# Four residual buffers, sums of the last groups placed tile by tile behind blocks, and the first chunk's blocks an iteration later

## The edit

- The first chunk's blocks are planned to begin one iteration later (iterations 10 to 14 instead of 9 to 14). The two iterations that scatter this chunk run no blocks or fewer than four of them ("not burst"): in those, all of a group's scatters now stand at the head of the next iteration, where before a part stood ahead of the power that the group's RMS scale needs.
- Iteration 32, the first without a graph group, counts twice when a chunk's blocks are divided over iterations: chunk 3's 31 blocks run as 5, 5, 5, 4, 4, 8 instead of 6, 5, 5, 5, 5, 5.
- Groups 18 to 31 are no longer summed two to an iteration behind a chunk's last block's iteration: a tile is summed behind a block, one per block from block 129 (six behind the chunk's last block) and two per block from block 160. 12 tiles are left after the last block (19 before).
- Four residual buffers instead of two. A group's residual is loaded behind the block four before its first sum, as soon as its buffer is free; its store is issued one block after its last sum. In the tail SyncE thus waits for neither at an iteration's border.
- Expert number and "is it new" come in one register load, as a number from 0 to 15, taken apart by a remainder and a comparison.
- The rows of a block in `xs` and `ys` go to partitions two by two, so that a partition's piece is 2 KB long instead of two of 1 KB.
- On VectorE a preceding block's output is now formed ahead of the low part of the current block's gelu instead of behind it.

The diff, without the declarations of buffers and semaphores that only change in number or name:

```diff
@@ -21,7 +21,9 @@
 BS = 256
 SCATTER_GROUPS = 3
 TAIL_BLOCKS = 8
-TAIL_COMBINE = 2
+GATHER_LAG = 6
+RES_AHEAD = 4
+FREE = 2
 
 
 class Plan:
@@ -53,7 +55,8 @@
                 self.scatter[it] = list(range(g0 + k, min(g0 + k + SCATTER_GROUPS, g0 + ng)))
                 it += 1
             free = it
-            self.avail.append(it)
+
+            self.avail.append(it + (c == 0))
 
         self.run, self.it_of = {}, [0] * n
         n, it = 0, 0
@@ -63,29 +66,66 @@
             later = [a for a in self.avail if a > it]
             if it > NG:
                 k = min(left, TAIL_BLOCKS)
+            elif later:
+
+                room = [1 if i < NG else FREE for i in range(it, later[0])]
+                k = -(-left * room[0] // sum(room))
             else:
-                k = -(-left // (later[0] - it)) if later else left
+                k = left
             self.run[it] = list(range(n, n + k))
             for m in range(n, n + k):
                 self.it_of[m] = it
             n, it = n + k, it + 1
 
-        self.combine = {}
-        it = 0
-        for c, (g0, ng, n0, nb) in enumerate(self.chunks):
-            it = max(it, self.it_of[n0 + nb - 1] + 1)
-            g = g0
-            while g < g0 + ng:
-                k = 1 if it <= NG else TAIL_COMBINE
-                self.combine.setdefault(it, [])
-                k = max(0, min(k - len(self.combine[it]), g0 + ng - g))
-                self.combine[it] += list(range(g, g + k))
-                g += k
-                if g < g0 + ng:
-                    it += 1
-        self.iterations = max(self.combine) + 1
-
-        assert [g for i in sorted(self.combine) for g in self.combine[i]] == list(range(NG))
+
+        self.front, self.after, self.rest = {}, {}, []
+
+        self.combine, self.res_first, self.res_after = {}, {}, {}
+        self.store_after, self.store_end = {}, {}
+        last_of = [n0 + nb - 1 for _, _, n0, nb in self.chunks]
+        g = 0
+        for it in range(NG + 1):
+            if g == NG or self.it_of[last_of[self.chunk_of_group[g]]] >= it:
+                continue
+            u = list(range(GB * g, GB * g + GB))
+            self.combine[it] = self.res_first[it] = [g]
+            if it < NG:
+                self.front[it], u = u[:2], u[2:]
+            blocks = self.run[it]
+            for k, n in enumerate(blocks[1:]):
+                now = -(-len(u) // (len(blocks) - 1 - k))
+                self.after[n], u = u[:now], u[now:]
+            self.store_end[it] = [g]
+            g += 1
+        u = GB * g
+        for n in [m for m in range(self.blocks) if self.it_of[m] > NG]:
+
+            rate = 2 if n > last_of[-2] else 1
+            for _ in range(rate):
+                if u < GB * NG and n >= last_of[self.chunk_of_group[u // GB]] + GATHER_LAG:
+                    self.after.setdefault(n, []).append(u)
+                    u += 1
+        self.rest = list(range(u, GB * NG))
+        block_of = {u: n for n in self.after for u in self.after[n]}
+        end = self.blocks - 1
+        loaded_at = 0
+        for h in range(g, NG):
+            first = block_of.get(GB * h, end)
+            self.combine.setdefault(self.it_of[first], []).append(h)
+
+            loaded_at = max(loaded_at, first - RES_AHEAD, *[n for n in self.store_after if h - 4 in self.store_after[n]])
+            if GB * h - 13 in self.rest:
+                loaded_at = None
+            if loaded_at is not None:
+                self.res_after.setdefault(loaded_at, []).append(h)
+            else:
+                loaded_at = end
+            if GB * h + GB - 1 in block_of and block_of[GB * h + GB - 1] < end:
+                self.store_after.setdefault(block_of[GB * h + GB - 1] + 1, []).append(h)
+        self.iterations = it_end = self.it_of[end] + 1
+        stored = [h for n in self.store_after for h in self.store_after[n]]
+        self.store_last = [h for h in range(g, NG) if h not in stored]
+        self.res_last = [h for h in range(g, NG) if h not in [x for n in self.res_after for x in self.res_after[n]]]
 
     def row_of(self, n):
 
@@ -264,11 +304,11 @@
         b2_in = sb("b2_in", [P, 2, D])
         b1_of = sb("b1_of", [P, KC, NBLK])
 
-        late = sb("late", [P, 8192])
+        late = sb("late", [P, 10240])
         xst = late[:, 0:3072].rearrange("p (s b d) -> p s b d", s=3, b=GB)
         yg = late[:, 3072:5120].rearrange("p (s k d) -> p s k d", s=4, k=2)
-        res = late[:, 5120:7168].rearrange("p (s b d) -> p s b d", s=2, b=GB)
-        yb = late[:, 7168:8192].rearrange("p (s t d) -> p s t d", s=2, t=BT)
+        res = late[:, 6144:10240].rearrange("p (s b d) -> p s b d", s=4, b=GB)
+        yb = late[:, 5120:6144].rearrange("p (s t d) -> p s t d", s=2, t=BT)
         W1_stage = late[:, 0:2048].rearrange("p (k h) -> p k h", k=KC)
         W2_stage = late[:, 2048:4096].rearrange("p (j d) -> p j d", j=NJ)
         W1T = late[:, 4096:6144].rearrange("p (j d) -> p j d", j=NJ)
...
@@ -355,7 +395,8 @@
         def block_rows(dram, n):
             c = plan.chunk_of[n]
             k = plan.row_of(n) - plan.chunks[c][2]
-            return dram[c % 2][k * BS:(k + 1) * BS, :].rearrange("(t p) d -> p t d", p=P)
+
+            return dram[c % 2][k * BS:(k + 1) * BS, :].rearrange("(p t) d -> p t d", p=P)
 
         def burst(it):
 
@@ -395,9 +436,9 @@
                 c = plan.chunk_of[n]
                 if n < plan.chunks[c][2] + 2:
                     sp.wait_ge(S["rc"], RC * (c + 1))
-                e = sp.value_load(expert_no[0:1, plan.row_of(n):plan.row_of(n) + 1], min_val=0, max_val=NE - 1)
-                new = sp.value_load(fresh[0:1, plan.row_of(n):plan.row_of(n) + 1], min_val=0, max_val=1)
-                known[n] = e, new
+
+                v = sp.value_load(load_no[0:1, plan.row_of(n):plan.row_of(n) + 1], min_val=0, max_val=2 * NE - 1)
+                known[n] = v % NE, v < NE
 
             def load_first(n):
                 know(n)
@@ -444,6 +485,16 @@
                 m = plan.rows_after(n)
                 if m is not None:
                     load_rows(m)
+
+            def load_res(g):
+                if g >= 4:
+                    sp.wait_ge(S[f"out{g % 4}"], 16 * (g // 4))
+                sp.wait_ge(S["res_out"], 16 * (g + 1))
+                sp.dma_start(res[:, g % 4, :, :], x2_dram[g].rearrange("p (b d) -> p b d", b=GB)).then_inc(S[f"res{g % 4}"], 16)
+
+            def store_group(g):
+                sp.wait_ge(S["sum"], GB * (g + 1))
+                sp.dma_start(out[g * GB:(g + 1) * GB, :, :].rearrange("b n d -> n b d"), res[:, g % 4, :, :]).then_inc(S[f"out{g % 4}"], 16)
 
             load_x(0)
             load_adj(0)
@@ -506,11 +557,8 @@
                     sp.dma_start(xn2_dram[q], xn2[:, :, :].rearrange("p b d -> p (b d)")).then_inc(S["norm_out"], 16)
                     sp.wait_ge(S["res"], GB * (q + 1))
                     sp.dma_start(x2_dram[q], x2[:, :, :].rearrange("p b d -> p (b d)")).then_inc(S["res_out"], 16)
-                for g in plan.at(plan.combine, it):
-                    if g >= 2:
-                        sp.wait_ge(S[f"out{g % 2}"], 16 * (g // 2))
-                    sp.wait_ge(S["res_out"], 16 * (g + 1))
-                    sp.dma_start(res[:, g % 2, :, :], x2_dram[g].rearrange("p (b d) -> p b d", b=GB)).then_inc(S[f"res{g % 2}"], 16)
+                for g in plan.at(plan.res_first, it):
+                    load_res(g)
                 for n in plan.rows_first(it):
                     chunk_rows(n)
                     load_rows(n)
@@ -539,20 +587,27 @@
                     m = plan.first_weights_after(n)
                     if m is not None:
                         load_first(m)
-                    for k in plan.outs_after(n):
-                        after_out(k)
+                    for o in plan.outs_after(n):
+                        after_out(o)
                     m = plan.turned_after(n)
                     if m is not None:
                         after_turn(m)
-                    for k in plan.outs_after(n):
-                        store_block(k)
+                    for o in plan.outs_after(n):
+                        store_block(o)
+                    for g in plan.at(plan.store_after, n):
+                        store_group(g)
+                    for g in plan.at(plan.res_after, n):
+                        load_res(g)
                     if n + 1 in plan.at(plan.run, it):
                         know(plan.first_weights_after(n + 1))
-                for g in plan.at(plan.combine, it):
-                    sp.wait_ge(S["sum"], GB * (g + 1))
-                    sp.dma_start(out[g * GB:(g + 1) * GB, :, :].rearrange("b n d -> n b d"), res[:, g % 2, :, :]).then_inc(S[f"out{g % 2}"], 16)
-            for s in range(2):
-                sp.wait_ge(S[f"out{s}"], 16 * (NG // 2))
+                for g in plan.at(plan.store_end, it):
+                    store_group(g)
+            for g in plan.store_last:
+                store_group(g)
```

(53 more changed lines are left out.)

## What the kernel has to compute

```python
# layernorm without scale; x (128,128,256), adj (128,128,128)
h = layernorm(x)
agg = eps * h + einsum('bnm,bmd->bnd', adj, h)
h = silu(rmsnorm(agg @ W1 + b1, rms_w))          # 256 -> 1024
x = x + h @ W2 + b2                              # 1024 -> 256
t = layernorm(x).reshape(-1, 256)                # 16384 tokens
rw, re = top_k(softmax(t @ router_w.T), 2); rw = rw / rw.sum(-1)
combine = zeros(16384, 8) with rw at re
y = t
for e in range(8):
    y = y + combine[:, e:e+1] * (gelu(t @ w1[e] + b1[e]) @ w2[e] + b2[e])
out = x + y
```

## Where the time went without the edit

| what | value |
|---|---|
| median of 3 runs | 1972.74 us (1971.35 to 1973.35) |
| profiled execution, its own time | 1971.91 us |
| span of its profile | 1970.2 us |
| TensorE (PE) busy | 1695.7 us, 86% |
| VectorE (DVE) busy | 1343.4 us, 68% |
| ScalarE (ACT) busy | 908.8 us, 46% |
| GpSimd (POOL) busy | 751.6 us, 38% |
| DMA packets | 233487, 359.74 MB, mean 183 GB/s |
| matmuls in 1650 to 1700 us | busy 17.84 of 50 us, granted clock 0.70 |
| matmuls in 1850 to 1900 us | busy 34.66 of 50 us, granted clock 0.95, DMA share 0.97 |

### Its profile

The page is one execution under the profiler, slowest core; times in us unless marked ns, Lnnn a source line. Parts: engine busy times, 40 slices in busy tenths (PEclk is TensorE's granted clock), DMA queues, the critical chain, the costliest instruction groups (busy, mean ns, idle before and its releaser), DMA issues. The chain is left out here.

```text
span 1970.2 us, 34308 instructions
## 1 busy us (share of the span) xinstructions
PE 1695.7 (86%) x11751; PEld 1546.5 (78%) x11751; DVE 1343.4 (68%) x2919; ACT 908.8 (46%) x1521; POOL 751.6 (38%) x689
## 2 busy tenths in 40 slices
PE   6998988889999989999989999998999995677870
PEld 5887876689988889888888888888888885577760
DVE  3778778557777777777867777876777775355453
ACT  2544433345555545554444555554555552334430
POOL 2212213741112663221764233376233247472236
PEclk8999999889999999999999999999999997788995
DMA  6446433444344665545656544666554468698886
GB/s 200 141 148 223 142 101 102 152 143 139 119 136 135 212 203 170 178 143 163 208 184 207 164 145 153 205 202 208 190 163 127 145 230 281 210 310 261 274 293 191
DMA packets 233487, 359.74 MB, mean 183 GB/s; under 512 B 20529, under 2 KB 185313, under 8 KB 233185
## 3 DMA queue, kind: packets, MB, share of 16 engines
q1 hardware_dynamic: 208496, 290.37, 44.8%
q0 software_dynamic: 24576, 67.14, 10.2%
q10 hardware_dynamic: 240, 0.03, 0.0%
HBM read 344.88 MB, written 154.14 MB: 253 GB/s over the span
## 5 line engine op out<-in xcount | busy, mean ns | idle before, releaser
L613 POOL DMA_INDIRECT late<-ys,slot x256 | 261.0, 1019 | 191.6 <-issue 87.7
L1195 PE MATMUL O<-W_hi,act_hi 128*128 128x256 f32 x1024 | 303.8, 297 | 26.7 <-DVE act_lo L1024 26.1
L599 POOL DMA_INDIRECT xs<-late,slot x256 | 259.1, 1012 | 121.4 <-issue 74.1
L1024 DVE TENSOR_TENSOR act_lo<-y,act_hi 128x512 fp32r<-128x512 f32 x256 | 233.8, 913 | 86.9 <-ACT act_hi L708 85.0
L1196 PE MATMUL O<-W_lo,act_hi 128*128 128x256 f32 x1024 | 287.9, 281 | 0.0
L1197 PE MATMUL O<-W_hi,act_lo 128*128 128x256 f32 x1024 | 287.8, 281 | 0.0
L702 ACT ACTIVATE y<-y,cols 128x512 f32<-128x512 f32 x256 | 184.4, 720 | 195.2 <-DVE y L1019 193.9
L771 ACT ACTIVATE gelu<-F,b_of 128x256 f32<-128x256 f32 x340 | 142.8, 471 | 268.4 <-PE F L1197 234.4
L1130 DVE TENSOR_TENSOR gelu_lo<-gelu,gelu_hi 128x512 fp32r<-128x512 f32 x170 | 117.5, 691 | 202.7 <-ACT gelu_hi L776 202.6
L1195 PE MATMUL F<-bT_hi,w_in 128*128 128x256 f32 x680 | 217.3, 320 | 40.4 <-DMA w_in<-w1d 39.7
L1195 PE MATMUL A<-agg_hi,W_hi 128*128 128x512 f32 x512 | 212.6, 415 | 22.9 <-DVE y L1019 21.7
(11 more groups left out here) (166 smaller groups left out, 4031.2 us busy)
## 6 DMA issues: line engine op xcount, KB each, us to landing
w_in<-w1d SPq DMA_DIRECT2D x170, 512.0 KB
w_in<-w2d SPq DMA_DIRECT2D x170, 512.0 KB
xb<-xs SPq DMA_DIRECT2D x170, 256.0 KB
ys<-late SPq DMA_DIRECT2D x170, 256.0 KB
b_in<-b2d SPq DMA_DIRECT2D x170, 128.0 KB
x_in<-in_x_dram SPq DMA_DIRECT2D x32, 512.0 KB, 6.1
xn2d<-xn SPq DMA_DIRECT2D x32, 512.0 KB, 3.9
x2d<-x SPq DMA_DIRECT2D x32, 512.0 KB, 3.5
```

What stands on the lines that cost most here:

```text
L599: pool.indirect_dma_start(xs_dram[c % 2], bass.IndirectOffsetOnAxis(ap=slot[:, c % 3, t, k:k + 1], axis=0), xst[:, g % 3, b, :], None).the ...
L613: pool.indirect_dma_start(yg[:, u % 4, k, :], None, ys_dram[c % 2], bass.IndirectOffsetOnAxis(ap=slot[:, c % 3, (g - g0) * GB + b, k:k + 1 ...
L1024: dve.tensor_tensor(act_lo[:, J(g, j) % NA, :], y[:, J(g, j) % NA, :], act_hi[:, J(g, j) % NA, :].bitcast(F32), ALU.subtract).then_inc(S[" ...
L1195: pe.matmul(dst, hi, m_hi, start=start, stop=False, skip_group_check=True)
```

## Measured

New time over old: 0.9831, so faster.

The kernel after takes 1939.42 us in the median of four runs (1936.23 to 1940.68), where the kernel before takes 1972.37 us: a ratio of 0.9831, with a 95% interval of 0.9814 to 0.9848. The profiled execution took 1939.45 us, with a span of 1937.2 us. That is 33 us less, and not the 52 us that were forecast.

The account below looks back on a forecast made before the run. TensorE was taken to set the pace while it has both graph groups and blocks, with the change acting where it waits. The terms summed as -12 -12 -22 -14 +8 = -52 us, giving 1921 us, range 1900 to 1948.

Parts of the forecast that it names:

- four terms: TensorE's waits: first chunk's scatter -12 us, rows before chunk 4's blocks -12, weights behind that -22 (+8 not won), end -14.
- The weights' waits in the tail: Behind chunk 4's first rows, TensorE waits 39.7 us for first and 5.7 for second weights; about 22 us saved.
- the transfers' own limit: Near the end the DMA engines were 97% busy and the transfers stay; 8 us counted as not won.
- a little help: Block rows moving as 2 KB pieces were said to help a little, with no size given.
- The end: Behind the last matmuls, 12 tiles left and residual loads ahead: some 38 us instead of 53, about 14 us saved.
- The first chunk: At its scatter, TensorE's waits of 8.5 us for the diagonal and 7.0 for rows nearly go: about 12 us saved.
- part may come back: GpSimd then has 24 issues in a row, 30 us of an iteration of some 38; no size given for the loss.
- The gap before chunk 4's blocks: TensorE's 23.8 us wait for rows the last scatter releases; three moved blocks at 3.3 to 5 us fill about 12.
- The strongest way to the other side: Gathers hold VectorE and SyncE's loads 1 to 2 us per last block, scatters delay groups: about 1985 us; slower 0.04.
- Its other half: GpSimd's 30 us row of scatters delays the first chunk's groups, helping eat the gain; no size of its own.
- small change: 2 KB pieces to help a little; one register load instead of two, counted within the weights' waits' about 22 us.

## Afterwards

### Why the kernel became faster, and why by 33 us and not by 52

The kernel gained 33 us where 52 were forecast; 1939.4 us still lies in the forecast's range of 1900 to 1948 us. Of its four terms, one came to nothing, one was too large, and two had the right size for reasons that hold only in part.

**The main cause** is the new tail as a whole: the last groups' sums stand tile by tile behind blocks, and four residual buffers let SyncE issue their loads and stores there. With the tail's sums, stores and residual loads put back at the iterations' borders, two residual buffers, and all else of the change kept, the kernel took 1965.2 us, where it took 1939.4 with them and 1972.4 before: 26 of the 33 us. The two profiled executions are 24.4 us apart: 14.4 us behind the last matmul (51.2 against 36.8), 6.9 us between chunk 4's first block and the last matmul (220.8 against 213.9), and 3.7 us between group 16 and that block, which no run explains.

The largest piece, the shorter end, is shown. It shrank (51.8 us before, 36.8 after) because the sums are placed behind blocks: 20 gathers are left behind the last matmul instead of 32, and at 1.25 us from one to the next those 12 account for 15.0 us. With the sums behind blocks but two residual buffers there were again 20 gathers, and the end took 36.6 us.

What gave the 6.9 us between the blocks stays open. It is not a shorter wait for weights: between 1630 and 1925 us TensorE waited 36.0 us for weights without the new tail and 35.4 us with it (45.4 us before), and SyncE waited 19.5 and 16.2 us for output stores to land. The same 1277 matmuls were busy 173.1 us at a granted clock of 0.89 without it and 168.4 us at 0.94 with it. But two kernels with the same new tail, one with the first chunk's part undone and one with chunk 3's old division, took 213.5 us at a clock of 0.91 and 218.3 us at 0.88 over this stretch, so a part of the 6.9 us can be chance.

The four buffers are what makes the new placing pay. With the sums behind blocks and two buffers the kernel took 1959.6 us: 20.2 us more than with four, and 5.6 us less than with the old tail, where the intervals of the two ratios overlap. The placing then took 14.6 us off the end (51.2 to 36.6) and lost 12.1 us between the blocks (220.8 to 232.9). There SyncE stood 51.8 us waiting for stores to land before it could load a residual (16.2 us with four), the weights behind it in its order left late, and TensorE waited 46.5 us for weights (35.4). Four buffers in the old order were not run, so 5.6 and 20.2 us are steps in this order and not the worth of two independent parts. The Trainium skill, page "DMA: Bandwidth & Descriptors", section "Anatomy of one DMA — SWDGE (gpsimd) path", states that the DMA engines do not wait on semaphores and that the issuing sequencer waits before it dispatches. That section is on GpSimd's path; SyncE's timeline with two buffers shows the same: a store issued at 1772.21 us, the load behind it at 1780.35 us, and the weights behind that at 1781.63 us.

**The weights' waits in the tail** were forecast to give 22 us, less 8 us for the transfers' own limit: -14 us. The forecast's reason was that SyncE sits on output stores and sums ahead of the weight loads, and that four buffers, later stores and a single register load take this away. The size was right: the stretch from block 124's gelu to the last matmul fell by 13.3 us, and TensorE's wait for weights from 45.4 us (39.7 for first, 5.7 for second) to 35.4 us (21.8 and 13.6), so that a part of it moved from the first weights to the second. The reason holds only in part. SyncE's wait for output stores went from 17.9 to 16.2 us, though it now falls behind 1874 us, where few weights are left to load. And as said above, the wait for weights is as short with the old tail. It grew to 42.2 us with a second register load per block, and to 39.0 us with block rows in 1 KB pieces, which the forecast had as a little help.

**The end** was forecast as 38 us instead of 53, called 14 us though it is 15. The measured 36.8 instead of 51.8 us is as good as that, but by luck: the forecast's own terms (7 us for a block's store, 16 gathers at 1.25 us, 2.8, 1 and 6) add up to 36.8 us and not 38, and two of them miss. The chain that ended last has no block store: GpSimd's row begins 1.9 us behind the last matmul. And the row has 20 gathers, not 16. The forecast also named the two residual loads of 6 us in the chain, and what counts is the row of gathers. With the old tail and all else of the change, the end's 51.2 us held 32 gathers, and VectorE's wait of 12.7 us for residual loads did not lie on the chain that ended last.

**The first chunk** was forecast to give 12 us; it gave nothing that shows (+1.4 us from group 8's scale to group 16's, and 1940.5 us with this part undone against 1939.4). This is the step that failed. The forecast took the waits for the diagonal (8.5 us) and for rows (7.0 us) as removed, and mentioned the row of 24 scatters on GpSimd only as a risk ("part may come back"). The trace of after shows what the row does (start, duration, operation of GpSimd):

```profile
389.49 1.38 POOL L708 TENSOR_TENSOR rstd<-var_eps,neg_half 128x4 f32<-128x4 f32 x1 [6.00 <-DVE var_eps L1038]
391.05 1.12 POOL L654 DMA_INDIRECT xs<-late,slot  x1 [0.18 <-issue]
...
421.84 0.96 POOL L654 DMA_INDIRECT xs<-late,slot  x1 [0.30 <-issue]
422.81 1.28 POOL L636 TENSOR_TENSOR adj_in<-adj_in,eps_ident 128x512 f32<-128x512 f32 x1
424.03 2.35 POOL L683 TENSOR_TENSOR x_in<-x_in,b_row 128x1024 f32<-128x1024 f32 x1
426.32 1.04 POOL L694 TENSOR_TENSOR rrms<-ms,neg_half 128x4 f32<-128x4 f32 x1
```

The iteration's scatters run from 391.05 to 422.8 us. Two small tensor operations follow, and only then, at 426.32 us, the power that the RMS scale of the next group needs. The trace shows GpSimd's instructions one after the other, and its work between two powers did not shrink. Before, 16 scatters and then the 8 ahead of the power stood between the powers of 335.04 and 379.66 us, and the next row had 16, behind which no diagonal was waited for. After, two rows of 24 stand between the powers of 336.78, 381.45 and 426.32 us, so the 44.6 us between two powers came twice (44.7 and 44.9). TensorE waited 8.7 and 7.3 us for the diagonals formed from these powers, 16.7 us with a third, short wait: 15.5 us of waits (8.5 for the diagonal, 7.0 for rows) became 16.7.

**The gap before chunk 4's blocks** was forecast to give 12 us, as three blocks moved into it; the stretch to block 124 fell by 7.8 us. The direction was right and the size was not, because the filling of the gap doesn't decide when it ends. It ends with a row of 48 scatters and 8 gathers on GpSimd. Its first and last issue before:

```profile
1606.37 1.01 POOL L599 DMA_INDIRECT xs<-late,slot  x1 [20.50 <-DMA late<-xn2d]
...
1679.59 0.97 POOL L599 DMA_INDIRECT xs<-late,slot  x1 [0.30 <-issue]
```

and after:

```profile
1602.15 1.01 POOL L654 DMA_INDIRECT xs<-late,slot  x1 [17.94 <-DMA late<-xn2d]
...
1674.83 0.97 POOL L654 DMA_INDIRECT xs<-late,slot  x1 [0.30 <-issue]
```

The row takes 73.2 us before and 72.7 after, and block 124's gelu comes 11.6 and 11.7 us behind its last issue's start. Only what stood ahead of the row counts. In the iterations up to 30, 21 blocks of chunk 3 ran before and 19 run now: two blocks of some 3.3 us (from group 28's to group 29's scale it took 56.0 us with six blocks before and 52.7 us with five after), an estimate of about 7 us. The third moved block ran while the row was already under way. With the old division of chunk 3's blocks alone put back the kernel took 1950.9 us in the median, with a spread of 17 us: its 11 us show a gain, and leave its size between 5 and 14 us.

**The strongest way to the other side**, gathers between the blocks that hold VectorE and with it SyncE, did not come: between 1688 and 1900 us VectorE did wait 11.8 us for gathered rows, but SyncE waited 0.7 us for a sum. Its other half, GpSimd's row of scatters, did delay the first chunk's groups, by about as much as the part saved.

**What the forecast had as small change was not small.** With block rows in 1 KB pieces again the kernel took 1947.4 us, with the second register load again 1949.1 us. Yet all but the tail part together gave only 7.2 us (1965.2 against 1972.4). Undone one at a time from the finished kernel, the tail part costs 26 us, chunk 3's division 11, the single register load 10, the 2 KB pieces 8 and the first chunk's part 1: 56 us, for a gain of 33. They are not additive. A reading that no run isolates is that with the border waits gone SyncE's own instructions and the transfers are what is left between a block and its weights. The new order of VectorE's work on a block's output was undone by itself in no run, so its worth is not shown.

### What to carry to other kernels

Work that is left behind the last matmul counts in full: 12 gathers fewer there were 15 of the 33 us. Moving such work between the blocks puts its loads and stores into the queue that also issues the weights, so look there for a load that waits for a store of the same buffer. With two buffers the move lost 12 us between the blocks of the 15 it won at the end; with four it kept them. Before moving work on an engine that runs in order, ask whether the engine's work between two results that others wait for gets less; if not, the wait only changes its name. And a gap is shortened at the chain that ends it, not by filling it.

### What was not expected of the hardware

An output store of 512 KB took 8.1 us from issue to landing while the DMA engines were busy, in the run with two buffers (4.9 us is the median of before), and that sets how far ahead a buffer must be free. With half the row packets (233487 to 189961 packets in all, the same 359.7 MB) and the tail's new order together, the last stretch moved 316 GB/s (1690 to 1900 us of after) where it moved 277 GB/s before (1690 to 1918 us); with 1 KB pieces alone back the kernel was 8 us longer. A second register load per block on SyncE, with its register work 0.5 us of issue time, made the kernel 9.7 us longer by the medians; of the 8.1 us between the two profiled executions, 6.8 us lie in the stretch of the last 46 blocks.
